# A two-layer graph network kernel: mask loads of the first four edge chunks moved into earlier steps of the node pass, attribute loads issued ahead of the masks' waits

### Which function is being tuned?

```python
def _pna_forward(x, edge_index, W_pre, b_pre, W_post, b_post, W_lin, b_lin):
    src, dst = (edge_index[0], edge_index[1])
    n = x.shape[0]
    h = jnp.concatenate([x[dst], x[src]], axis=-1)
    m = h @ W_pre.T + b_pre
    deg = jax.ops.segment_sum(jnp.ones((m.shape[0],), m.dtype), dst, num_segments=n)
    deg_c = jnp.maximum(deg, 1.0)[:, None]
    has_edge = (deg > 0)[:, None]
    mx = jax.ops.segment_max(m, dst, num_segments=n)
    mn = jax.ops.segment_min(m, dst, num_segments=n)
    ...
    mean = s1 / deg_c
    var = s2 / deg_c - mean * mean
    std = jnp.sqrt(jax.nn.relu(var) + EPS)
    agg = jnp.concatenate([mx, mn, mean, std], axis=-1)
    log_deg = jnp.log(deg_c + 1.0)
    scaled = jnp.concatenate([agg, agg * log_deg, agg / log_deg], axis=-1)
    out = jnp.concatenate([x, scaled], axis=-1) @ W_post.T + b_post
    return out @ W_lin.T + b_lin
...
h = jnp.maximum(_layernorm(x, axis=-1), 0.0)
x = x + _L0_gnn_ref(h, edge_index, ...)
h = jnp.maximum(_layernorm(x, axis=-1), 0.0)
x = x + _L1_gnn_ref(h, edge_index, edge_attr_128, ...)   # relu([x, mean of attr] @ W1 + b1) @ W2 + b2
```

### What was edited?

The five mask loads of a chunk become a helper, `load_masks`. For edge chunks 0 to 3 it is called at the head of the node steps 90 to 93 (`first` = 6 + 21 * 4 = 90), where it was called behind the node steps 96 to 99. For the later chunks it stays in the edge steps, with the same waits, but behind the attribute load of the same step, where it was ahead of it.

```diff
+            def load_masks(c, i):
+                s = c % 4
+                m = sem(f"e_masks_in{s}")
+                for dst_sb, row in ((keep, keep_row), (reset, reset_row), (lift, lift_row), (inv, inv_row),
+                                    (keepm, keepm_row)):
+                    sp.dma_start(dst_sb[:, s, :],
+                                 row[bass.ds(c * CHUNK + i * (EU * CHUNK), CHUNK)]
+                                 .rearrange("(a w) -> a w", a=1).to_broadcast([P, CHUNK])).then_inc(m, 16)
+
             def node_step(k, i):
...
+                first = N_LOOP + N_LOOPS * NU
+                if first <= k < first + 4:
+
+                    if k == first:
+                        sp.wait_ge(r, 80)
+                    load_masks(k - first, 0)
                 c = k + 5
                 if node(c):
...
             def edge_step(k, i):
-                c = k + 4
-                if edge(c):
-                    s = c % 4
-                    if c == 0:
-                        sp.wait_ge(r, 80)
-                    if c >= 4:
-
-                        sp.wait_ge(sem("e_max"), c - 3 + EU * i)
-                        sp.wait_ge(sem("e_min"), c - 3 + EU * i)
-                        sp.wait_ge(sem("e_mean_b"), c - 3 + EU * i)
-                        sp.wait_ge(sem("e_sq_mean"), c - 3 + EU * i)
-                        sp.wait_ge(sem("e_attr_run"), c - 3 + EU * i)
-                    m = sem(f"e_masks_in{s}")
-                    for dst_sb, row in ((keep, keep_row), (reset, reset_row), (lift, lift_row), (inv, inv_row),
-                                        (keepm, keepm_row)):
-                        sp.dma_start(dst_sb[:, s, :],
-                                     row[bass.ds(c * CHUNK + i * (EU * CHUNK), CHUNK)]
-                                     .rearrange("(a w) -> a w", a=1).to_broadcast([P, CHUNK])).then_inc(m, 16)
                 c = k + 2
                 if edge(c):
                     s = c % 2
...
+                c = k + 4
+                if edge(c) and c >= 4:
+                    s = c % 4
+                    sp.wait_ge(sem("e_max"), c - 3 + EU * i)
+                    sp.wait_ge(sem("e_min"), c - 3 + EU * i)
+                    sp.wait_ge(sem("e_mean_b"), c - 3 + EU * i)
+                    sp.wait_ge(sem("e_sq_mean"), c - 3 + EU * i)
+                    sp.wait_ge(sem("e_attr_run"), c - 3 + EU * i)
+                    load_masks(c, i)
```

### What did one profiled run look like?

How to read it: one execution, slowest core, us unless ns; L and a number is a source line. 1 busy time by engine, 2 the same in 40 slices (tenths; PEclk the granted TensorE clock), 3 DMA queues, 4 the chain that set the end, 5 groups by cost and what they waited for, 6 DMA issues and landing times.

```text
span 1452.9 us, 33937 instructions
## 1 busy us (share of the span) xinstructions
PE 1377.7 (95%) x8207; PEld 1155.7 (80%) x8207; DVE 1267.3 (87%) x4128; ACT 1136.8 (78%) x2760; POOL 1095.8 (75%) x1281
## 2 busy tenths in 40 slices
PE   3699999999999995999999999999999999999994
PEld 2599999999999994688888877788888877788883
DVE  4899999999999993888898888888888888888881
ACT  1699999999999993777777777777777777777772
POOL 0777777777777776678888888888888888888832
PEclk9799999999999998999999999999999999999997
DMA  2355555555555555434444444444444444444400
GB/s 83 133 204 203 206 204 203 202 202 204 203 204 202 210 184 177 134 115 123 132 118 121 119 123 120 124 124 130 140 122 125 124 124 124 125 126 129 123 23 15
DMA packets 128442, 210.96 MB, mean 145 GB/s; under 512 B 19710, under 2 KB 66041, under 8 KB 128394
## 3 DMA queue, kind: packets, MB, share of 16 engines
q1 hardware_dynamic: 106442, 162.88, 34.5%
q0 software_dynamic: 21952, 47.55, 10.8%
HBM read 123.96 MB, written 90.27 MB: 147 GB/s over the span
## 4 chain that ended last, share of the span: by engine, by line
POOL 39%; PE 37%; issue 19%; DVE 2%; DMA 1%; SPq 1%; ACT 0%; POOLq 0%; DVEq 0%
PE bank L547 13%; POOL y L456 13%; POOL rows L418 12%; POOL hs L418 10%; PE bank L556 6%; POOL pause_go L410 5%; PE bank L566 3%; PE bank L568 3%; PE bank L567 3%; PE bank L530 3%; PE bank L538 3%; DMA b_post_col<-in_L_gnn_b_post 1%; DMA table<-rows 0%; PE bank L487 0%; PE bank L588 0%
## 5 line engine op out<-in xcount | busy, mean ns | idle before, releaser
L418 POOL DMA_INDIRECT rows<-table,index x196 | 216.0, 1102 | 60.8 <-issue 60.8
L456 POOL DMA_INDIRECT y<-nout,index x196 | 208.8, 1065 | 46.5 <-issue 46.3
L581 PE MATMUL bank<-comb_lo,agg_hi 128*128 128x384 f32 x588 | 229.7, 391 | 1.4 <-ACT bank L863 1.2
L418 POOL DMA_INDIRECT hs<-table,index x196 | 191.5, 977 | 34.2 <-issue 24.8
L385 POOL TENSOR_TENSOR runs<-rows,b_all 128x512 f32<-128x512 f32 x98 | 126.0, 1286 | 112.4 <-DVE rows L1062 112.4
L547 PE MATMUL bank<-w_sb,nut 128*128 128x128 f32 x1568 | 200.7, 281 | 0.7 <-ACT nut L780 0.7
L547 PEld LDWEIGHTS bank<-w_sb,nut 128*128 128x128 f32 x1568 | 182.7, 192 | 19.0 <-issue 10.4
L585 PE MATMUL bank<-comb_hi,agg_lo 128*128 128x384 f32 x588 | 197.6, 336 | 0.1
L582 PE MATMUL bank<-comb_hi,agg_hi 128*128 128x384 f32 x588 | 197.7, 336 | 0.0
L762 ACT ACTIVATE nh<-rows,nms,nrs 128x128 f32<-128x128 f32 x392 | 161.8, 483 | 0.9 <-DVE nms L1035 0.3
L588 PE MATMUL bank<-comb_sd,agg_sd 128*128 128x384 f32 x392 | 157.9, 484 | 0.0
(11 more groups left out here) (174 smaller groups left out, 3794.2 us busy)
## 6 DMA issues: line engine op xcount, KB each, us to landing
table<-rows SPq DMA_DIRECT2D x98, 512.0 KB, 3.4
nx<-in_x SPq DMA_DIRECT2D x98, 256.0 KB, 2.8
y<-nout SPq DMA_DIRECT2D x98, 256.0 KB, 2.0
inv<-inv_row SPq DMA_DIRECT2D x49, 256.0 KB, 4.9
keepm<-keepm_row SPq DMA_DIRECT2D x49, 256.0 KB, 5.7
attr<-in_edge_attr SPq DMA_DIRECT2D x48, 256.0 KB
keep<-keep_row SPq DMA_DIRECT2D x49, 128.0 KB, 3.7
reset<-reset_row SPq DMA_DIRECT2D x49, 128.0 KB, 4.4
```

The source lines that it names most:

```text
L418: pool.indirect_dma_start(out=to[:, s, j, :], out_offset=None, in_=of, in_offset=bass.IndirectOffsetOnAxis(ap=column(which, c, j), axis=0) ...
L456: pool.indirect_dma_start(out=out, out_offset=bass.IndirectOffsetOnAxis(ap=column(2, c, j), axis=0), in_=eout[:, c % 2, j, :], in_offset=None,
L581: pe.matmul(acc[:, 0:SCALERS * P], hi, w_lo, start=False, stop=False, skip_group_check=True)
```

### What were the times without the change?

| what | value |
|---|---|
| device time, median of 3 | 1456.8 us (1455.87 to 1459.47) |
| device time of the profiled execution | 1454.69 us |
| span of the profiled execution | 1452.9 us |
| TensorE matmul (PE) busy | 1377.7 us, 95% |
| VectorE (DVE) busy | 1267.3 us, 87% |
| ScalarE (ACT) busy | 1136.8 us, 78% |
| GpSimd (POOL) busy | 1095.8 us, 75% |
| mean granted TensorE clock, share of full speed | 0.982 |
| DMA moved, mean | 210.96 MB, 145 GB/s |

### What was predicted before the run?

TensorE was taken as busy throughout node and edge passes, so only the passage between them could shorten: -5.0 - 0.7 + 0.3 = -5.4 us, giving 1451.4 us, range 1448.0 to 1456.0.

### What happened to the run time?

The kernel needs nearly the same time, 0.38% less.

The kernel with the change took 1451.93 us (median of 6, 1450.49 to 1454.03), the kernel before 1457.53 us (median of 6, 1455.87 to 1459.47). The ratio is 0.9962 with a 95% interval of [0.9952, 0.9972]: faster by 0.38%, or 5.6 us (4 to 7 us by the interval). The forecast was 1451.4 us, 1448.0 to 1456.0.

The account below looks back on a forecast made before the run.

Parts of the forecast that it names:

- The mechanism: Passage from node to edge pass: last table store, behind five mask loads, holds the gathers; TensorE and GpSimd move 5.0 us.
- The slow landing of the store: Last table store before edge pass: 6.71 us landing beside mask traffic, estimated half without it, so landed about 550.2 us.
- The start of the gathers: First edge gathers on GpSimd: start at about 550.6 us instead of 555.62, 5.0 us earlier.
- the buffers of the node pass would absorb the moved loads: Node steps 90 to 93: stores or loads land 2 to 3 us late, four-deep buffers absorb it, cost 0 to 1 us.
- the sum: Whole kernel: -5.0 (gathers start) - 0.7 (second chunk's gathers) + 0.3 (node steps) = -5.4 us.
- Another 0.7 us: Second edge chunk's gathers, 3.65 us in landing: without neighbouring mask loads, about 0.7 us more gain.
- The attribute order: Edge steps: the earlier attribute load gives nothing, as no engine waits for it.
- The way to the other side: Node steps 90 to 93: filled queues idle TensorE 2 to 3 us each, up to 8 lost, near 1460 us; slower 0.05.

### Why was the prediction right in the total, and where its terms were off?

**The mechanism held.** The prediction said that the passage from node pass to edge pass is held by the last table store, which SyncE issues behind five mask loads and which lands late; that the edge pass then starts earlier as a whole; and that the gain is kept, since TensorE and GpSimd carry it. The main cause of the measured 5.6 us is this one store: five mask loads no longer stand ahead of it. With the masks of the first edge chunk alone put back ahead of that store, and those of the other three left in their new place, the kernel took 1457.78 us, 0.9995 of the time before, against 0.9962 with the whole change. With only the masks of that chunk put behind the store in the old kernel, it took 1455.08 us, 0.9982: about half of the gain. The other half needs the mask traffic out of the time of the first gathers as well. TensorE's idle time ahead of the first gathered rows fell from 12.74 to 7.82 us. TensorE's clock has no visible part in it: in both kernels the granted clock was 0.50, the lower of its two levels (1.2 GHz), at 565 to 570 us, where this gap ends, and from the first turn to the mask load of the edge chunk numbered 5 (counted from 0) it took 46.8 us before and 47.1 after.

**The slow landing of the store was read too small.** The prediction took 6.71 us for the store behind the mask loads and estimated half of it without them. With no mask load issued in the 9 us ahead of it the store landed in 3.21 us, and with masks issued right behind it the gathers started within 3.9 us of its issue, so the estimate holds. The slow landing is not a fixed 6.71 us: it took 7.74 and 7.75 us in two other executions with five mask loads ahead of it. The trace of before is of an execution of 1454.69 us against a median of 1457.53, and the term read from it alone came out about 1 us too small. The Trainium skill says in "DMA: Bandwidth & Descriptors", section "Queues, rings and completion order", that each DMA engine consumes the descriptors of a queue in ring order; these landings agree, with 6.71 to 7.75 us behind the loads and under 3.9 us ahead of them.

**The start of the gathers missed its size.** Forecast were 5.0 us earlier; measured were 3.2 us in the pair of traces. The step that failed is the one that the buffers of the node pass would absorb the moved loads at a cost of 0 to 1 us (0.3 in the sum). Table stores at 508 to 541 us, about node steps 90 to 95, landed in 7.7 us where it had been 3.5, some 4 us late and not 2 to 3. By the program GpSimd waits for them before it overwrites the rows, and it now waited 2.3 us in all where it had waited for none. The node pass ended 1.7 us later (1.3 and 1.2 us in two more kernels with mask loads in these steps); the path from GpSimd's waits to TensorE's short holes is argued from this and not traced. The last store was thus issued at 505.84 us after the first node turn, nearly as late as before (505.99), and the gain came from its landing alone. With the masks of the first three edge chunks three steps later, where the DMA share had been near 0.41, and those of the fourth in their old place, the node pass lost nothing. But the last store then waited for a late store ahead of it, and the ratio to the kernel before was the same, 0.9966 (1452.6 us).

**Another 0.7 us did not come.** The prediction took it that the gathers of the second edge chunk would land faster without mask loads beside them. The last of them landed in 3.95 us where it had been 3.65 (3.58 with the masks moved alone). That such traffic can delay gathers is shown by the kernel with only the store put first: its last gather of the first chunk took 5.48 us in landing, where it took 2.7 with no mask loads issued beside it, and gave back 2.7 of the 4.9 us won. The page "DMA: Bandwidth & Descriptors" of the Trainium skill states, in the section "Issuing engines are not separate DMA queues", that DMAs of SyncE and GpSimd run on the same 16 DMA engines and interleave; the 5.48 us agree with it. The value of moving more than the first chunk's masks lies here, and the prediction put it in the wrong place: not in the second chunk's gathers, which were not held before either, but in keeping the first chunk's gathers undisturbed once they start early.

**The attribute order gives nothing**, as forecast: alone it measured 0.9995 [0.9985, 1.0005].

**The way to the other side** was that filled queues stop the node pass for 2 to 3 us in each of three or four steps. The queues did fill (DMA share 1.05 at 520 to 525 us, 0.59 before), but the whole pass lost 1.7 us.

**The total** came close (1451.4 against 1451.93 us) in part by luck. Two misses made the forecast gain too large: 1.4 us of the loss in the node pass and the 0.7 us of the second gathers. One made it too small: the slow landing was about 1 us longer in two of three executions than in the trace that was read. With these corrections the sum is 5.4 - 1.4 - 0.7 + 1.0 = 4.3 us, an estimate at the low end of the measured 4 to 7. Single traces spread as widely: counted from TensorE's first node turn to the mask load of the edge chunk numbered 5, the two traces with all masks in their old places give 572.59 and 574.71 us, the two with all four chunks moved into steps 90 to 93 give 569.78 and 568.86, so 2.8 to 5.9 us of gain. Why one and the same store landed in 6.71 us once and in 7.74 us another time is left open.

### What carries over to other kernels?

At a passage between two passes, look in the issuing engine's program for bulk loads that stand ahead of the one transfer that the next pass waits for; here five loads ahead of one store delayed the start of the next pass's gathers by 4.9 us, and with five loads right behind it the store still landed in under 3.9 us. When such loads are moved, ask where their bytes go: into a pass that already held the DMA engines at 0.6 they more than doubled the landing times of its stores, and beside the first gathers they delayed those, so that the order that freed the store alone gave only half. Count marks from a point inside the pass, and take terms of a few microseconds from two executions, since the ends of single traces here differ by 1 to 2 us for reasons of the first 45 and the last 27 us.

### What did the runs show of the hardware that was not expected?

- A 512 KB store behind five broadcast loads (896 KB) landed in 6.71 to 7.75 us, whether or not further loads followed; in the steady node pass it was 3.5 us.
- With the mask loads in the node pass, the 256 KB stores to `y` went from 2.0 to 7.9 us in landing and the table stores from 3.5 to 7.7 us at a DMA share of 88.8%, and TensorE's pass still lost only 1.7 us over these 33 us.
- The end of an execution varies with the granted clock. The part from the mask load of edge chunk 5 to the start of VectorE's last result varied from 822.8 to 824.4 us over the seven kernels, whose edge loops do the same work, and all of the spread lies behind the result of the last chunk but one (810.2 us in every trace). In the 3 us behind that point TensorE did no matmul in any of the seven. In the stretch of 9 to 12 us behind that result the granted clock was 1.00 in the three traces in which the last result followed after 12.7 to 13.3 us, and 0.65 to 0.82 in the four in which it took 13.9 to 14.2 us. The two stretches, before and then after, as in the earlier trace rows:

```profile
1434.50:1437.50 3.00, 2.22 (x15) 1.68 (x14) 0.00 (x0) 1.37 (x3) 0.00 (x0) 1.00 0.00 0
```
```profile
1432.45:1435.45 3.00, 2.30 (x5) 1.00 (x3) 0.00 (x0) 1.34 (x3) 0.00 (x0) 0.65 0.00 0
```

What decides how soon the clock comes back is left open.
